# Compressed scores masked on VectorE by a predicated copy, with x held in SBUF and two buffers of parts

### Which function is being tuned?

```python
xn = _layernorm(x, axis=-1)
# attention, three branches (compressed blocks of 16 tokens, the 4 best blocks, a window of 32)
k_c = k_pad.reshape(B, H, nb, G * D) @ Wck
v_c = v_pad.reshape(B, H, nb, G * D) @ Wcv
c_ok = pos[:, None] >= blk_end[None, :]
s_b = jnp.einsum('bhtd,bhnd->bhtn', q, k_c) / scale
logits_c = jnp.where(c_ok, s_b, NEG)
out_c = jnp.einsum('bhtn,bhnd->bhtd', jax.nn.softmax(logits_c, axis=-1), v_c)
_, top_idx = jax.lax.top_k(logits_c, r_eff)          # r_eff = 4
out_s = ...   # softmax attention over the tokens of the 4 best blocks
out_l = ...   # softmax attention over the window
out = gates[..., 0:1] * merge(out_c) + gates[..., 1:2] * merge(out_s) + gates[..., 2:3] * merge(out_l)
attn = out @ Wo
# FFN: a gated MLP, plus 1024 product-key experts (top 8 per head, 4 heads)
x = x + attn + mlp + experts_states
```

### Which lines change?

In the unit stage `lc` is preset to the masked value, and one predicated copy on VectorE writes the allowed scores into it; GpSimd's add goes, and GpSimd does the copy of the best four before its first weighted sum. All of x is loaded into SBUF in the setup stage, where the statistics, the square roots and the first normalization are also done; setup copies move from VectorE to ScalarE, each TensorE job waits for its own weights, and some masks and the big unit weights are made or loaded in the token stage. `parts` gets two buffers, with a store semaphore for each. The first unit's keys are loaded through ScalarE's queue. In the final stage all loads and stores are issued by SyncE in batch order, and batch 0's attention is loaded at the end of the unit stage.

```diff
@@ setup stage @@
+                for dst, src, to in (
+                        (xin[:, 0, :, :], xv[0], batch_in[0]),
+                        (wq[:, :, :], Wq.rearrange("(a p) n -> p a n", p=P), wq_in),
+                        (rq[:, :, :], Rq.rearrange("(a p) n -> p a n", p=P), rq_in),
+                        (kn[:, :, :], keys.rearrange("(a h) k p n -> (h k) a (p n)", a=2), kn_in),
+                        (dn[:, :, :], down.rearrange("(a p) n -> p a n", p=P), dn_in),
+                        (wk[:, :, :], Wk.rearrange("(a p) n -> p a n", p=P), proj_in),
+                        (wv[:, :, 0:C], Wv.rearrange("(a p) n -> p a n", p=P), proj_in),
+                        *((xin[:, b, :, :], xv[b], batch_in[b]) for b in range(1, B)),
+                        (bgb[:, :], bg.rearrange("(o n) -> o n", o=1).broadcast_to([P, 3]), proj_in)):
+                    sp.dma_start(dst, src).then_inc(to, 16)
                 sp.wait_ge(cleared, 3)
                 for dst, src in ((wck, Wck), (wcv, Wcv)):
...
+                sp.wait_ge(proj_in, 3 * 16)
                 sp.wait_ge(diag, 16 * 16)
...
-                pe.wait_ge(loaded, 21 * 16)
-                pe.wait_ge(identity, 2)
+                pe.wait_ge(identity, 1)
...
+                    if job[0] in lots:
+                        pe.wait_ge(*lots[job[0]])
@@ token stage @@
-            parts = sb("parts", [P, 2, 3, 2, T], BF16)
+            parts = sb("parts", [P, 2, 2, 3, 2, T], BF16)
...
-                    if after:
-                        sp.wait_ge(xn_ready.sem, xn_ready.at(t))
-                        sp.dma_start(xin[:, t.half, :, :], row(xv, i + 2)).then_inc(x_in[t.half], 16)
                     if n:
                         store_tokens(n)
+                    store_parts(t)
                     if n:
                         store_products(n)
...
-                    act.wait_ge(stored["qf"].sem, stored["qf"].before(n))
-                    act.wait_ge(stored["parts"].sem, stored["parts"].before(n))
+                    stored_before(act, "qf", n)
+                    stored_before(act, "parts", n)
...
                     if n:
                         split(n)
-                    if after:
-                        deviation(after)
@@ unit stage, GpSimd @@
-                for m, val in ((lc[:, :, :, NB:NB + 4], LOWEST), (strike[:, :, :, 4:8], LOWEST), (bmax[:, :, :, :], 0.0),
+                for m, val in ((lc[:, :, :, 0:NB], NOT_YET), (lc[:, :, :, NB:NB + 4], LOWEST), (strike[:, :, :, 4:8], LOWEST), (bmax[:, :, :, :], 0.0),
...
-                def compressed(t):
-                    Q.wait_read(pool, t, "lc")
-                    done("lc_done", g_.tensor_tensor(lc[:, :, :, 0:NB], lc[:, :, :, 0:NB],
-                                                     block_no[:, :, None, :].broadcast_to([P, TT, HG, NB]), ALU.add))
...
-                    weights(t, (1,))
-                    if n:
-                        compressed(n)
+                    if n:
                         selection(n, now=t)
-                    weights(t, (2, 3))
+                    weights(t, (1, 2, 3))
@@ unit stage, VectorE @@
                     Q.wait_full(dve, t, "lc")
-                    Q.released("lc", v.tensor_tensor(
-                        lc[:, :, :, 0:NB], Q.bank("lc")[:, :].rearrange("p (i h n) -> p i h n", i=TT, h=HG),
-                        block_ok[:, :, None, :].broadcast_to([P, TT, HG, NB]), ALU.mult))
+                    pad_wait(10)
+                    Q.released("lc", v.copy_predicated(
+                        lc[:, :, :, 0:NB], block_ok[:, :, None, :].bitcast(mybir.dt.uint32).broadcast_to([P, TT, HG, NB]),
+                        Q.bank("lc")[:, :].rearrange("p (i h n) -> p i h n", i=TT, h=HG)))
 
                 def best_blocks(t):
 
-                    need(dve, "lc_done", t)
+                    Q.wait_read(dve, t, "lc")
                     pad_wait(0)
@@ final stage @@
-                sp.dma_start(ar[:, 0, :, :], s_o[0].rearrange("i p c -> p i c")).then_inc(a_in[0], 16)
+                sp.wait_ge(batch_in[0], 32)
+                sp.dma_start(yr[0][:, :, :], ys[0]).then_inc(batch_in[0], 16)
                 for b in range(1, B):
-                    sp.dma_start(ar[:, b, :, :], s_o[b].rearrange("i p c -> p i c")).then_inc(a_in[b], 16)
+                    sp.dma_start(ar[b][:, :, :], s_o[b].rearrange("i p c -> p i c")).then_inc(batch_in[b], 16)
+                    sp.dma_start(yr[b][:, :, :], ys[b]).then_inc(batch_in[b], 16)
...
+                    R.wait_read(sp, t, "o1")
+                    sp.dma_start(ov[t.index], yr[t.index][:, :, :]).then_inc(done, 16)
...
-                for b in range(B):
-                    act.dma_start(yr[:, b, :, :], ys[b]).then_inc(y_in[b], 16)
                 act.wait_ge(armed, 1)
```

More of the change, by code:

```diff
@@ L208, in build @@
         wo = sb("wo", [P, 2, C])
+        ar0 = sb("ar0", [P, TT, C])
         pad = sb("pad", [P, 12])
         units_in = sem("units_in")
+        batch_in = [sem(f"batch_in{b}") for b in range(B)]
         projecting = outer.enter_context(ExitStack())
@@ L222, in build, with normalize @@
         bgb = sb("bgb", [P, 3])
+        xin = sb("xin", [P, B, TT, C])
+        xn = sb("xn", [P, TT, C])
+        stats = sb("stats", [P, B, TT, 6])
+        mv = sb("mv", [P, B, TT, 2])
+        std = sb("std", [P, B, TT])
+        rstd = sb("rstd", [P, B, TT])
+        eps = sb("eps", [P, 1])
+        _, _, sem = make(projecting)
+        xn_ready = Signal(sem("xn_ready"), TT)
+        xv = x.rearrange("b (i p) c -> b p i c", p=P)
+        def normalize(b):
+            for i in range(TT):
+                nc.vector.tensor_scalar(xn[:, i, :], xin[:, b, i, :], mv[:, b, i, 0:1], rstd[:, b, i:i + 1],
+                                        ALU.subtract, ALU.mult).then_inc(xn_ready.sem, 1)
         inner = ExitStack()
@@ L293, in keep @@
                                             pattern=pattern, channel_multiplier=cm))
+                g.memset(eps[:, :], 1e-5)
                 g.memset(b1[:, :, :, :], 0.0).then_inc(cleared, 1)
-                g.memset(wck[:, :, :], 0.0).then_inc(cleared, 1)
-                g.memset(wcv[:, :, :], 0.0).then_inc(cleared, 1)
-                for m in (ident, identb):
+                for k, m in enumerate((ident, identb)):
                     ch.link(g.memset(m[:, :], 0.0))
@@ L300, in _ @@
                                     pattern=[[-1, P]], channel_multiplier=1).then_inc(identity, 1)
[L301 to L319, removed]
-                    g.memset(m[:], 1.0)
[L321 to L331, removed]
+                    g.memset((wck, wcv)[k][:, :, :], 0.0).then_inc(cleared, 1)
+                for m in (any_ok, head_rows):
+                    g.memset(m[:], 1.0)
+                ch.link(g.memset(quad_rows[:, :], 1.0))
                 keep(any_ok[:, :], [[P, TT]], -BLK, 1, 0.0)
@@ L337, in _ @@
                 keep(quad_rows[:, :], [[32, HG]], 31, -1, 0.0)
+                for m in (causal_ts, causal_st, window_st):
+                    g.memset(m[:, :], 0.0)
+                ch.link(g.memset(window_off[:, :], 0.0))
+                keep(causal_ts[:, 0:64], [[-1, 64]], 0, 1, NEG)
+                keep(causal_st[:, :], [[1, 64]], 0, -1, NEG)
+                keep(window_st[:, :], [[1, P]], 0, -1, NEG)
+                keep(window_st[:, :], [[-1, P]], WIN, 1, NEG)
+                keep(window_off[96:128, :], [[-1, 32]], 0, 1, NEG)
+                ch.link(g.memset(headones[:, :, :], 0.0))
+                for q in range(4):
+                    rows = slice(32 * q, 32 * q + 32)
+                    ch.link(g.memset(headones[rows, q, :], 1.0))
             jobs = ([("wqT", h) for h in range(2)] + [("rqT", i) for i in range(4)] + [("kT", 0)]
@@ L391, in _, with statistics @@
                 v = nc.vector
-                dve.wait_ge(loaded, 21 * 16)
+                def statistics(b):
+                    dve.wait_ge(batch_in[b], 16)
+                    for i in range(TT):
+                        last = v.bn_stats(stats[:, b, i, :], xin[:, b, i, :])
+                    ch.link(last)
+                    for i in range(TT):
+                        last = v.bn_aggr(mv[:, b, i, :], stats[:, b, i, :])
+                    last.then_inc(var_ready, 1)
+                statistics(0)
+                dve.wait_ge(std_ready, 1)
+                ch.link(v.reciprocal(rstd[:, 0, :], std[:, 0, :]))
+                normalize(0)
+                for b in range(1, B):
+                    statistics(b)
+                dve.wait_ge(std_ready, 2)
+                v.reciprocal(rstd[:, 1:B, :], std[:, 1:B, :])
+                dve.wait_ge(bias_in, 6 * 16)
                 ch.link(v.tensor_copy(b3[:, :, :, :], b1[:, :, :, :]))
@@ L398, in _, with deviation, copy @@
                 v.tensor_tensor(bias3[64:96, :, :, :], b2[64:96, :, :, :], b4[64:96, :, :, :], ALU.subtract)
+            @block.scalar
+            def _(act):
+                for h in range(8):
```

(160 more changed lines are left out.)

135 lines of the change are left out of this document (40 added, 95 removed).

### What does the profiler show before the change?

How to read it: one execution, slowest core, us unless ns; L and a number is a source line. 1 busy time by engine, 2 the same in 40 slices (tenths; PEclk the granted TensorE clock), 3 DMA queues, 4 the chain that set the end, 5 groups by cost and what they waited for, 6 DMA issues and landing times. The chain is left out here.

```text
span 1778.3 us, 42038 instructions
## 1 busy us (share of the span) xinstructions
PE 1572.6 (88%) x14000; PEld 1151.6 (65%) x14096; DVE 1171.4 (66%) x4539; ACT 988.7 (56%) x1784; POOL 973.9 (55%) x886
## 2 busy tenths in 40 slices
PE   3888849999999999999999999999999999999877
PEld 2565526666666666666666666666666666666657
DVE  3444357677777777777777777777777777777712
ACT  0666515566566556555555555555566655555541
POOL 4444445556565556565666665666655656556620
PEclk8889969999999999999999999999999999999989
DMA  6445430111111111111111111111111111111026
GB/s 190 144 161 173 168 111 26 30 39 35 31 35 37 37 35 37 34 37 37 37 37 37 37 37 37 37 37 37 37 37 37 37 37 37 37 37 38 8 69 222
DMA packets 151611, 105.09 MB, mean 59 GB/s; under 512 B 63336, under 2 KB 145688, under 8 KB 151576
## 3 DMA queue, kind: packets, MB, share of 16 engines
q1 hardware_dynamic: 143128, 96.27, 18.2%
q10 hardware_dynamic: 8448, 8.39, 1.4%
HBM read 64.45 MB, written 40.16 MB: 59 GB/s over the span
## 5 line engine op out<-in xcount | busy, mean ns | idle before, releaser
L1097 POOL TENSOR_TENSOR sumxy<-xy 128x1024 f32<-128x1024 f32 x128 | 241.0, 1904 | 0.0
L1334 DVE TENSOR_REDUCE bmax<-q_bank 128x32 f32<-128x512 f32 (+3 forms) x512 | 223.9, 486 | 22.2 <-PE q_bank L1571 19.6
L1571 PE MATMUL q_bank<-ko,qo 96*128 96x512 bf16 (+3 forms) x512 | 147.4, 315 | 97.7 <-DVE bmax L1334 97.7
L1187 ACT ACTIVATE pts<-k_bank 128x512 f32<-128x512 f32 (+2 forms) x384 | 181.0, 491 | 83.4 <-PE k_bank L1607 78.9
L1121 POOL TENSOR_TENSOR cw<-cw,mw 128x1024 f32<-128x1024 f32 x64 | 150.3, 2348 | 111.1 <-ACT mw L1208 111.1
L1121 POOL TENSOR_TENSOR cw<-mw 128x1024 f32<-128x1024 f32 x32 | 75.0, 2344 | 205.6 <-ACT mw L1208 205.6
L1430 DVE SCALAR_TENSOR_TENSOR mw<-sumxy,c,ex 128x1024 f32<-128x1024 f32 x128 | 176.3, 1397 | 5.7 <-ACT ex L1202 3.2
L1553 PE MATMUL f_bank<-xt,wfg 128*128 128x128 f32 x1024 | 171.8, 299 | 1.8
L1553 PE MATMUL f_bank<-xt,wfu 128*128 128x128 f32 x1024 | 172.9, 295 | 0.0
L1553 PEld LDWEIGHTS f_bank<-xt,wfu 128*128 128x128 f32 x1024 | 160.0, 209 | 11.9
L1553 PEld LDWEIGHTS f_bank<-xt,wfg 128*128 128x128 f32 x1024 | 153.9, 208 | 12.4
(11 more groups left out here) (234 smaller groups left out, 3670.2 us busy)
## 6 DMA issues: line engine op xcount, KB each, us to landing
qo<-s_qs SPq DMA_DIRECT2D x192, 64.0 KB, 2.2
ko<-s_ks SPq DMA_DIRECT2D x192, 64.0 KB, 2.3
s_qs<-parts SPq DMA_DIRECT2D x8, 768.0 KB, 3.6
s_ks<-parts SPq DMA_DIRECT2D x8, 768.0 KB, 5.6
s_v<-vo SPq DMA_DIRECT2D x8, 544.0 KB, 3.0
vv<-s_v SPq DMA_DIRECT2D x32, 136.0 KB, 2.3
xin<-in_L_attn_x_dram SPq DMA_DIRECT2D x8, 512.0 KB, 6.7
s_xt<-xT SPq DMA_DIRECT2D x8, 512.0 KB, 6.7
```

Source lines behind the costliest of these rows:

```text
L1097: done("sum_done", g_.tensor_tensor(sumxy[:, h, :, :], xy[:, 0, h, 0:XK, None].broadcast_to([P, XK, KEYS]), xy[:, 1, h, None, :].broadcast ...
L1187: last = s.activation(pts[:, h, OFFS[j]:OFFS[j] + n], bank[:, 0:n], ACT.Exp)
L1334: last = v.tensor_reduce(bmax[:, i, h, 0:n], Q.bank(job)[:, o:o + n * BLK].rearrange("p (n j) -> p n j", j=BLK), AX.X, ALU.max)
L1571: last = mm(bank[:, o:o + n], qo[0:SP3, t.half, h, P * i:P * i + P], ko[0:SP3, t.half, h, 0:n], start=True, stop=(i > 0))
```

### What were the times without the change?

| | |
|---|---|
| median of 3 runs (lowest, highest) | 1778.67 us (1777.25, 1783.29) |
| profiled execution, its span | 1779.99 us, 1778.3 us |
| busy: TensorE, VectorE, ScalarE, GpSimd | 1572.6 (88%), 1171.4 (66%), 988.7 (56%), 973.9 (55%) us |
| mean granted TensorE clock | 0.93 |
| setup stage, token stage | to about 28 us, about 28 to 237 us |
| unit stage, final stage | about 237 to 1716 us, to the end |
| a unit in the middle | 46 us |
| TensorE idle before the queries of L1571, whole span | 97.7 us, all put down to block maxima of L1334 |
| final stage: first transposes on TensorE, first eviction on ScalarE, last add | 1729.28, 1738.11, 1774.17 us |

### What was predicted before the run?

TensorE was taken to bound the unit stage, standing still once in each unit. Units 115, token stage 30, final stage 12 and first keys 2 us off 1779 gave 1620 us; it predicted 1622 us, range 1565 to 1690 us.

### Did it help?

Faster: a run takes 10.3% less time than it did.

The changed kernel takes 1595.68 us (median of 4 runs, 1593.12 to 1597.13) against 1777.96 us before (1776.81 to 1783.29): a ratio of 0.8968, 95% interval 0.8946 to 0.899, so 182 us less. The profiled execution took 1597.13 us, its span is 1595.4 us, and the mean granted TensorE clock rose from 0.93 to 0.97.

A forecast was written before the change was run, and what follows sets the result against it.

The forecast's parts named there:

- The search starts earlier: Unit stage: with the add gone, VectorE's search starts near 1007, some 3.5 us earlier, a little more than TensorE's pause.
- The add or the order: Unit stage: taking out GpSimd's 1.27 us add and copying the best four at once together start the search 3.5 us earlier.
- The clock: Unit stage, after TensorE's pause: the stretch at granted clock 0.50 costs another 2 to 3 us a unit; 2.3 us used.
- What VectorE gives back: Unit stage: at most 5.4 us a unit, but VectorE becomes the nearest limit through the heads, so 3.7 us; 115 us.
- The token stage: Token stage: VectorE's waits for x and ScalarE's for stored parts go; 4 us a batch, about 30 us; setup nets 0.
- The ends: Final stage: evictions start without the 9 us before 1738.11, 12 us gained; first unit's keys give 2 us.
- The way to the other side: Unit stage: predicated copy takes some 5 us, pause and slow clock stay; setup 12 us worse; about 1790 us; slower 0.03.

### Why was the prediction right, and where its terms were off?

**The main cause.** Once in each unit TensorE stood still for about 2.8 us, because VectorE's search for the best compressed blocks was held up for about 3.9 us by an add on GpSimd that itself stood behind a weighted sum of 2.34 us. GpSimd's row just ahead of the add, in one unit of the kernel before, shows this sum, and that GpSimd had waited 6.83 us for ScalarE to make it possible:

```profile
1006.87 2.34 POOL L1121 TENSOR_TENSOR cw<-mw 128x1024 f32<-128x1024 f32 x1 [6.83 <-ACT mw L1208]
```

The pause also took TensorE's clock down from 2.4 to 1.2 GHz for the matmuls behind it. The change removes this delay. From the first unit's masking to the last's, 31 units, that is 84.3 us of TensorE's idle time and 58.3 us of its busy time, together 142.6 of the 182.9 us between the two spans. With the unit stage's two edits alone (predicated copy, and GpSimd's copy of the best four ahead of its sums) the kernel took 1634.1 us against 1780.1 us before, and its 31 units took 1257.2 us, much the same as the 1256.6 us of the full change. With both edits and 3.86 us of useless VectorE work put into the old gap the kernel was back at 1762.4 us, and 53.2 us of its loss was TensorE's busy time: the pause, and not what had caused it, brings the low clock.

**The search starts earlier.** The prediction put this at some 3.5 us. The interval from masking to search fell from 4.66 to 0.76 us, 3.90 us. This step held.

**The add or the order.** The prediction named both together. Each alone is nearly enough: the predicated copy alone took 1642.9 us, the order alone 1649.9 us. They take away the same pause (together they gain 146 us, alone 137 and 130 us), and the pause has room before it: of 3.86 us of VectorE work put back, only 71.8 / 31 = 2.3 us a unit became idle time.

**The clock.** The prediction estimated 2 to 3 us a unit and used 2.3 us; the busy time fell by 58.3 / 31 = 1.9 us a unit, of which a little need not be the clock's: with 2.00 us of useless work a unit instead of 3.86 us, TensorE's waits at that place were 0.40 to 0.98 us, the granted clock stayed at 1.00 from 300 us on, and its busy time was still 6.0 us above that with no useless work, over the 31 units. The Trainium skill, page "TensorE: Matmul & The Clock Gate", section "HAM oscillation — how this bites in real kernels", describes a loop whose wait in every step sends the clock down, so that the warm-up is paid in each step; this case's windows agree, with 0.50 behind each pause of 2.8 us and 1.00 once it is gone.

**What VectorE gives back.** This term was mis-sized. The prediction took at most 5.4 us a unit and brought it down to 3.7 us, because VectorE would become the nearest limit; 115 us in all. It gave no row for the 3.7 us. Measured are 4.60 us a unit, 142.6 us, and 146 us in all with the unit stage's two edits alone. Both halves were off. The 5.4 us was too high, since the 97.7 us of idle time that was divided by 31 also holds 10.4 us of waits of the first unit's lead, where nothing else is there to run; the changed kernel still has 10.0 us of them, most in one piece:

```profile
230.41 0.40 PE L1603 MATMUL q_bank<-ko,qo 96*128 96x256 bf16 x1 [8.40 <-DVE bmax L1365]
```

The 31 pauses themselves made 87.3 us, 2.8 us each. And nothing was given back: VectorE is busy for 1024.2 of 1256.6 us in the 31 units, yet TensorE is idle for only 17.7 us there. VectorE's work had been late by a fixed gap; it was not too much.

**The token stage.** The waits that the prediction named did go: VectorE's 59.7 us for x and ScalarE's 27.7 us for the stored parts have no row in the changed kernel. It took 4 us a batch for this, 30 us in all, and nothing from the start. Setup and token stage together gave 27.5 us, divided otherwise. TensorE's first transposes of x start at 33.49 us instead of 41.91 us, 8.4 us, although the stage itself opens some 3 us later: x and its square roots being ready beforehand was worth more than its loads cost. From there the seven steps from batch to batch take 19.5 us each instead of 22.8 us, 23.3 us together, and what follows the last batch's transposes takes 39.9 us instead of 35.7 us. With a single buffer of parts in the changed kernel the token stage is 21 us longer (1619.6 us in all), so in the new order the second buffer is needed for most of it. How the remaining gain divides between the loads of x and the square roots was not tried.

**The ends.** For the final stage the prediction took 12 us, and 6.7 us came. The idle 9 us before ScalarE's first eviction did go. They were the time in which ScalarE issued its eight loads, in the kernel before:

```profile
1724.04 13.97 ACTq L1867 DMA_DIRECT2D yr<-s_y x8
...
1738.11 1.08 ACT L1874 ACTIVATE aT<-fbank 128x512 f32<-128x512 f32 x2 [22.72 <-issue]
```

But batch 1's transposes then wait for the load of the FFN result. They do not read it; it counts on the same semaphore as the load of the attention that they do read. The changed kernel's timeline:

```profile
1548.18 1.97 PE L1882 MATMUL fbank<-ident,ar 128*128 128x128 f32 x8 [5.13 <-POOLq L1871]
...
1554.92 1.97 PE L1882 MATMUL fbank<-ident,ar 128*128 128x128 f32 x8 [4.76 <-DMA yr<-s_y]
```

Behind that both kernels run at TensorE's pace, 39.5 us before (from 1738.85 us) and 40.5 us after, so only the head of 14.9 us could shrink, and it became 7.1 us. The edits of this stage were not run alone; this is read from the two traces. For the first unit's keys on ScalarE's queue the prediction took 2 us. From the first load to the first matmul of the queries it is 10.9 us now and was 9.6 us: no gain. TensorE had waited only 0.9 us for these keys; its long wait there is for the stored normalized x, 7.5 us before and 10.3 us now.

**The way to the other side.** The prediction's case against itself was a slow predicated copy, some 5 us, that keeps the pause. Useless work of 3.86 us behind the copy did bring the pause back, but the copy itself takes 0.72 us. On the operation that was removed, the Trainium skill, "GPSIMD Engine Reference", section "4.1 Engine selection", advises VectorE for elementwise work and puts a two-input operation on GpSimd at about twice the time; this case's trace agrees, with 1.27 us for the add on GpSimd and 0.68 us for the multiply of the same size on VectorE. The time of the add was the smaller part of the harm, though: its place behind a sum of 2.34 us was the larger, as the run that kept the add and only moved it gained 130 of the 146 us.

In sum, the mechanism of the main gain (the late search, TensorE's pause, the low clock behind it) was right, and so were the sign and the size of the whole, with 1622 us forecast in 1565 to 1690 us and 1595.7 us measured. The limit that VectorE was to become did not appear. The total came nearer than its terms, which is in part luck: the term for the units was too small (115 us, against 149.7 us in the 31 units and the last one), and the three for the token stage, the final stage and the first keys were too large by 10.8 us together (44 us, against 27.5 + 6.7 - 1.0).

### What carries over to other kernels?

Where the busiest engine shows one pause of a fixed length in every step, follow it back through the other engines' program orders: a short operation on a lightly loaded engine can stand behind a long one that nobody waits for yet. Count such a pause twice, once as idle time and once as the slower clock of the matmuls behind it, read from the granted clock in windows of a few microseconds. Before writing a limit into the sum because another engine comes close, check whether that engine lacks time or merely starts late.

### What did the runs show of the hardware?

Pauses of TensorE of 2.28 to 2.85 us, one in each unit, were each followed by matmuls at a granted clock of 0.50. In the unit shown the pause of 2.57 us ended at 1007.10 us, and the window from 1011 to 1013 us is the first back at 0.92. Pauses of 0.40 to 0.98 us at the same place left the clock at 1.00 from 300 us to the end of the 31 units. What lies between was not run. A predicated copy of 128x512 from PSUM with a broadcast mask costs 0.72 us on VectorE, against 0.68 us for the multiply by the same mask.
